# A graph layer with experts: source columns first, 91 early chunks, zero fills among the gathers

**Trace summary.** One profiled execution on the slowest core, in us unless ns is written; L12 is line 12 of the kernel. 1 busy time (PEld: TensorE's weight loads), 2 busy tenths in 40 slices (PEclk: granted clock), 3 DMA queues, 4 the chain that ended last, 5 costly groups with the idle time before them and its releaser, 6 DMA issues. The chain is left out here.

```text
span 3439.4 us, 60389 instructions
## 1 busy us (share of the span) xinstructions
PE 2788.5 (81%) x15009; PEld 2009.6 (58%) x15146; DVE 1966.5 (57%) x6832; ACT 1186.2 (34%) x2847; POOL 2143.5 (62%) x2204
## 2 busy tenths in 40 slices
PE   3664888888888888888888888868999999999650
PEld 3543544444455555555555555538899889888540
DVE  6993444444455555555555555555555555555598
ACT  2992222222222222222222222224444444444239
POOL 4576777777777777777777777734555555545300
PEclk8886999999999999999999999989999999999885
DMA  8867444444444444444444444434544544444477
GB/s 344 328 182 237 132 129 129 128 129 128 128 146 135 137 136 134 149 134 136 135 148 136 135 137 135 136 113 128 157 139 146 168 139 130 152 149 132 140 269 245
DMA packets 275801, 539.24 MB, mean 157 GB/s; under 512 B 46441, under 2 KB 184014, under 8 KB 271296
## 3 DMA queue, kind: packets, MB, share of 16 engines
q0 software_dynamic: 102912, 274.26, 28.0%
q1 hardware_dynamic: 169904, 224.40, 19.4%
q10 hardware_dynamic: 2832, 38.69, 2.7%
HBM read 413.04 MB, written 128.92 MB: 158 GB/s over the span
## 5 line engine op out<-in xcount | busy, mean ns | idle before, releaser
L1307 POOL DMA_INDIRECT work<-h_table,src_cols x1570 | 1488.0, 948 | 493.9 <-issue 467.0
L1685 PE MATMUL ps<-work 128*128 128x257 f32 x3322 | 1072.3, 405 | 274.9 <-DMA work<-h_table,src_cols 251.0
L1685 PEld LDWEIGHTS ps<-work 128*128 128x128 f32 x3322 | 554.0, 190 | 712.2 <-issue 495.0
L1327 DVE TENSOR_TENSOR work<-rel_cols,ps 128x1152 f32<-128x1152 f32 x196 | 251.1, 1282 | 878.2 <-PE ps L1685 878.1
L1558 PE MATMUL ps<-none_w,none 128*128 128x512 bf16 x1257 | 478.5, 381 | 0.0
L1824 POOL DMA_INDIRECT picked<-ys,places x232 | 249.2, 1074 | 364.2 <-DVE ys L1894 344.5
L1941 PEld LDWEIGHTS ps<-xst,work 128*128 128x128 f32 x3648 | 443.2, 192 | 27.9 <-issue 15.9
L1941 PE MATMUL ps<-xst,work 128*128 128x128 f32 x3648 | 447.0, 276 | 10.6 <-issue 9.9
L1948 PE MATMUL ps<-work,hid 128*128 128x256 f32 x1824 | 436.0, 382 | 1.7
L1805 ACT ACTIVATE hid<-ps,b_cols 128x128 f32<-128x128 f32 x912 | 315.7, 367 | 169.2 <-PE ps L1941 126.4
L1948 PEld LDWEIGHTS ps<-work,hid 128*128 128x128 f32 x1824 | 328.6, 190 | 47.2 <-ACT hid L1805 11.7
(11 more groups left out here) (297 smaller groups left out, 3837.5 us busy)
## 6 DMA issues: line engine op xcount, KB each, us to landing
work<-in_L_gnn_w_dram SPq DMA_DIRECT2D x128, 512.0 KB, 4.7
work<-h_table,src_cols POOLq DMA_INDIRECT x1570, 2.8
picked<-acc ACTq DMA_DIRECT2D x1, 25088.0 KB, 114.3
pk<-picked SPq DMA_DIRECT2D x13, 1792.0 KB, 10.5
m_base<-acc ACTq DMA_DIRECT2D x1, 12642.0 KB, 37.3
acc<-m_base SPq DMA_DIRECT2D x14, 903.0 KB, 6.1
x_beta<-xr_x SPq DMA_DIRECT2D x98, 128.0 KB, 1.9
pk<-x_beta SPq DMA_DIRECT2D x14, 896.0 KB, 6.2
```

The lines of the kernel that those rows point to most:

```text
L1307: pool.indirect_dma_start(out=got[:, c % RING, 0:D], out_offset=None, in_=h_table[:, :], in_offset=bass.IndirectOffsetOnAxis(ap=src_cols[: ...
L1327: nc.vector.tensor_tensor(hot[:, (2 * t + h) % HOTS, 0:b - a, :], rel_cols[:, a:b].unsqueeze(2).broadcast_to([P, b - a, P]), lanes.unsquee ...
L1685: mm = nc.tensor.matmul(ps_flat[:, bank(t, k, w[0])], hot[:, (2 * t + (k >= HALF)) % HOTS, k % HALF if k >= HALF else k, :], got[:, c % RI ...
```

**Old kernel.**

- time, median of 3 runs: 3444.21 us (3441.14 to 3444.36)
- profiled execution: 3441.13 us, span 3439.4 us
- granted TensorE clock, mean: 0.951
- PE, DVE, ACT, POOL busy: 2788.5, 1966.5, 1186.2, 2143.5 us
- first gather of the second stage: at 303.99 us

**Reference program.**

```python
deg_out = clip(segment_sum(ones, src), 1.0);  deg_in = clip(segment_sum(ones, dst), 1.0)
h = x * rsqrt(deg_out)[:, None]
m = segment_sum(h[src], dst) * rsqrt(deg_in)[:, None]
x1 = (m @ W_gc + b_gc) + (x @ W_res + b_res)
y = x1 + top-2 mixture of 64 experts(x1)          # capacity 1024, gelu, 256 -> 512 -> 256
z = batch norm(y) * gamma + beta
out = layernorm(x + z)
```

**Patch.** Rows of src and dst are loaded first, and the check of the order of dst is loaded by ACT in one overlapping transfer. The first stage turns the source columns ahead of everything else, so that the gathers of x wait for them alone. ACT takes two of VectorE's copies. The words that tell TensorE which bank a chunk goes to ("where") were made by GpSimd ahead of its first gather, and are now made by VectorE behind the scaling of x. 91 chunks instead of 64 go by way of x_ahead, from the 7th tile on. m_base is filled for 7 tiles only, which every load of a base then reads. The fill of picked leaves the front: the second stage does it in 14 pieces, one for every 7 tiles, issued by SP. In its loop VectorE makes the one-hots and the eviction in another order, and TensorE's two small matmuls for early chunks stand behind chunk 10 of a tile instead of chunk 6.

```diff
-AHEAD = 64
+AHEAD = 91
...
-                        act.dma_start(m_base.rearrange("(p n r) w -> p n (r w)", p=P, n=7),
-                                      acc[:, NT * AW - ZEROS:NT * AW].unsqueeze(1).broadcast_to([P, 7, ZEROS])).then_inc(base_out, 16)
-                        act.dma_start(picked.rearrange("(p n r) d -> p n (r d)", p=P, n=14),
-                                      acc[:, NT * AW - ZEROS:NT * AW - ZEROS + NT // 7 * D].unsqueeze(1)
-                                      .broadcast_to([P, 14, NT // 7 * D])).then_inc(zeros_out, 16)
+                        act.dma_start(by_lane(m_base)[:, 0:SET, :], acc3[:, NT - SET:NT, :]).then_inc(base_out, 16)
...
-                if not general:
-                    keep_ahead(0, 14)
-                sp.wait_ge(zeros_out, 16)
                 sp.wait_ge(base_out, 16)
                 sp.dma_start(acc3[:, QT[3]:NT - 1, 0:D],
                              x[QT[3] * P:(NT - 1) * P, :].rearrange("(t p) d -> p t d", p=P)).then_inc(x_in, 16)
                 sp.dma_start(acc3[0:LAST, NT - 1, 0:D], x[(NT - 1) * P:N, :]).then_inc(x_in, 16)
                 if not general:
-                    keep_ahead(14, AHEAD)
+                    keep_ahead(0, AHEAD)
...
-                pool.wait_ge(before_kept, 1)
-                pool.wait_ge(w, 2)
-                nc.gpsimd.tensor_tensor(lead[:, 0:NT], n_before[0:1, :], begun_at[:, :], ALU.subtract).then_inc(w, 1)
...
-                nc.gpsimd.tensor_copy(where[:, :], slot[:, :])
                 if not general:
-                    pool.wait_ge(v, 16)
+                    pool.wait_ge(v, V_COLS)
...
+                flat = ps[:, 0:4, :].rearrange("p b n -> p (b n)")
+                dve.wait_ge(src_turned, 1)
+                cols = step(nc.vector.tensor_copy(src_cols[:, 0:CH], flat[:, 0:CH]))
+                assert cols == V_COLS
...
+                dve.wait_ge(v, summed)
+                steps = step(nc.vector.tensor_tensor(slot[:, :], none_yet[:, :], slot[:, :], ALU.add))
+                dve.wait_ge(v, steps)
+                nc.vector.tensor_copy(where[:, :], slot[:, :])
...
+                nc.scalar.copy(dstf[:, :, :], rows_d[:, :, :]).then_inc(dst_kept, 1)
+                act.wait_ge(rel_turned, 1)
+                nc.scalar.copy(rel_cols[:, 0:CH], ps[:, 0:4, :].rearrange("p b n -> p (b n)")[:, 0:CH]).then_inc(rel_kept, 1)
                 act.wait_ge(halves_set, 1)
...
-                pe.wait_ge(v, 5)
+                pe.wait_ge(v, V_SRC)
+                for j in range(RJ):
+                    mm = nc.tensor.transpose(ps[:, j // 4, (j % 4) * P:(j % 4 + 1) * P], srcf[:, j, :], ident[:, :])
+                mm.then_inc(src_turned, 1)
+                pe.wait_ge(v, V_BEGINS)
...
-        PICK_AT = 6
+        PICK_AT = 10
...
                     sp.dma_start(acc3[:, q * SET:(q + 1) * SET, :],
-                                 by_lane(m_base)[:, q * SET:(q + 1) * SET, :]).then_inc(base_in[q % 2], 16)
+                                 by_lane(m_base)[:, bass.ds(unusual * (SET * (q + 1)), SET), :]).then_inc(base_in[q % 2], 16)
+
+                def clear_picked(q):
+                    rows = picked.rearrange("(p n r) d -> p n r d", p=P, n=SETS)[:, q, :, :]
+                    sp.dma_start(rows, got[:, RING, 0:D].unsqueeze(1).broadcast_to([P, TOP_K * SET, D])).then_inc(zeros_out, 16)
...
+                    if slot % SET == 2 and slot < NT:
+                        clear_picked(slot // SET)
...
-                    if slot + 1 < NT:
-                        one_hots(slot + 1, 1)
-                        one_hot_x(slot + 1)
...
+                    if slot + 1 < NT:
+                        one_hots(slot + 1, 1)
+                        one_hot_x(slot + 1)
+                    if within(slot - 1):
+                        evict(slot - 1)
+                        degree(slot - 1)
                     if among(slot + 3):
                         code_hots(slot + 3 - FIRST_AHEAD)
                     if among(slot + 2):
                         edge_factors(slot + 2 - FIRST_AHEAD)
-                    if within(slot - 1):
-                        evict(slot - 1)
-                        degree(slot - 1)
```

More of the change, by code:

```diff
@@ L32 @@
 FREE = 30
-AHEAD = 64
+AHEAD = 91
 AHEAD_AT = 8
 SUP = 128
+SET = 7
 TOP_K = 2
@@ L69, in gnn_layer @@
     ROW = AW
-    ZEROS = NT // 7 * AW
     PIECES = 16
@@ L73, in gnn_layer @@
     HI0 = 200
-    SORT_P = 125
-    SORT_W = E // SORT_P
-    assert E % SORT_P == 0 and D % P == 0 and H % P == 0 and NT < HI0 and CHP % (2 * PIECES) == 0
+    SORT_STEP = E // P
+    SORT_W = E - (P - 1) * SORT_STEP
+    assert SORT_W > SORT_STEP and D % P == 0 and H % P == 0 and NT < HI0 and CHP % (2 * PIECES) == 0
     SW = NB // 2
@@ L86, in gnn_layer @@
     x_ahead = nc.dram_tensor("x_ahead", [AHEAD * P, D], F32).ap()
-    m_base = nc.dram_tensor("m_base", [NPAD, AW], F32).ap()
+    m_base = nc.dram_tensor("m_base", [NPAD + SET * P, AW], F32).ap()
     with ExitStack() as ctx:
@@ L114, in gnn_layer @@
         flag_i = sb("flag_i", [1, 1], I32)
-        zeros = sb("zeros", [P, AW], F32)
         place_lo = sb("place_lo", [P, TOP_K], F32)
@@ L144, in sem2 @@
                     return nc.alloc_semaphore(name)
-                dchk = t2("dchk", [P, SORT_W + 1], I32)
-                viol = t2("viol", [P, SORT_W], F32)
+                dchk = t2("dchk", [P, SORT_W], I32)
+                viol = t2("viol", [P, SORT_W - 1], F32)
                 vmax = t2("vmax", [P, 1], F32)
@@ L168, in _ @@
                     def _(sp):
[L170 to L175, removed]
+                        full = (RJ - 1) * P
                         for rows, edges in ((rows_s, src), (rows_d, dst)):
-                            full = (RJ - 1) * P
                             sp.dma_start(rows[:, 0:RJ - 1, :],
                                          edges[0:full * P].rearrange("(j p e) -> p j e", p=P, e=P)).then_inc(rows_in, 16)
+                        sp.wait_ge(pads_set, 2)
+                        for rows, edges in ((rows_s, src), (rows_d, dst)):
                             sp.dma_start(rows[0:CH - 1 - full, RJ - 1, :],
@@ L187, in _ @@
                     def _(act):
+                        act.dma_start(dchk[:, :], bass.AP(dst.tensor, dst.offset, [[SORT_STEP, P], [1, SORT_W]])).then_inc(edges_in, 16)
                         act.wait_ge(zero_set, 1)
-                        act.wait_ge(rows_in, 96)
-                        act.dma_start(m_base.rearrange("(p n r) w -> p n (r w)", p=P, n=7),
-                                      acc[:, NT * AW - ZEROS:NT * AW].unsqueeze(1).broadcast_to([P, 7, ZEROS])).then_inc(base_out, 16)
@@ L193, in _ @@
-                        act.dma_start(picked.rearrange("(p n r) d -> p n (r d)", p=P, n=14),
-                                      acc[:, NT * AW - ZEROS:NT * AW - ZEROS + NT // 7 * D].unsqueeze(1)
-                                      .broadcast_to([P, 14, NT // 7 * D])).then_inc(zeros_out, 16)
+                        act.dma_start(by_lane(m_base)[:, 0:SET, :], acc3[:, NT - SET:NT, :]).then_inc(base_out, 16)
+                        act.wait_ge(edges_in, 16)
                     @block.vector
@@ L205, in _ @@
                         nc.vector.memset(ahead[:, :], 0.0).then_inc(pads_set, 1)
                         nc.vector.memset(behind[:, :], 0.0).then_inc(pads_set, 1)
[L207 to L210, removed]
+                        nc.vector.memset(acc3[:, NT - SET:NT, :], 0.0).then_inc(zero_set, 1)
@@ L211, in _ @@
+                        nc.vector.memset(ones[:, :], 1.0)
+                        dve.wait_ge(edges_in, 16)
+                        nc.vector.tensor_tensor(viol[:, :], dchk[:, 0:SORT_W - 1], dchk[:, 1:SORT_W], ALU.is_gt).then_inc(viol_set, 1)
                         dve.wait_ge(viol_set, 1)
-                        dve.wait_ge(pads_set, 7)
-                        nc.vector.tensor_reduce(vmax[0:SORT_P, :], viol[0:SORT_P, :], AX_X, ALU.max).then_inc(paced, 1)
+                        nc.vector.tensor_reduce(vmax[:, :], viol[:, :], AX_X, ALU.max).then_inc(paced, 1)
@@ L223, in _ @@
                         dve.wait_ge(paced, 4)
-                        dve.wait_ge(pads_set, 7)
+                        dve.wait_ge(pads_set, 4)
                         for part_of in ((slice(0, P), slice(0, RJ - 1)), (slice(0, CH - (RJ - 1) * P), slice(RJ - 1, RJ))):
@@ L261, in columns @@
                 columns_and_degrees(nc, x, h_table, rows_s, rows_d, rows_1, acc3, ident, ones, iota_f, src_cols, rel_cols,
-                                    tile_off, where, zeros_out, base_out, f_out, f_table, work, f_edge, f_lanes, x_ahead, early_x_in, early_f_in, ps, N=N, D=D, CH=CH, CL=CL, RJ=RJ, NT=NT,
+                                    tile_off, where, base_out, f_out, f_table, work, f_edge, f_lanes, x_ahead, early_x_in, early_f_in, ps, N=N, D=D, CH=CH, CL=CL, RJ=RJ, NT=NT,
                                     LAST=LAST, STEPS=STEPS, AW=AW, PIECES=PIECES, GROUPS=GROUPS, HI0=HI0, PER=PER, EARLY=EARLY,
```

(166 more changed lines are left out.)

24 lines of the change are left out of this document (removed).

**Forecast.** The prediction took two stretches in sequence as the bound: the first stage up to the last store of h_table, then the GpSimd-paced gather loop. 34 + 22 - 2 = 54 us gave 3390 us, range 3372 to 3412.

**After the run.** The kernel now needs 1.7% less time.

| | before | changed |
|---|---|---|
| time, median | 3443.45 us (3441.14 to 3444.36) | 3386.77 us (3382.05 to 3387.83) |
| ratio | | 0.9832, interval 0.9816 to 0.9847 |
| span of the profiled execution | 3439.4 us | 3380.3 us |
| granted TensorE clock, mean | 0.951 | 0.950 |

The account below looks back on a forecast made before the run.

Parts of the forecast that it names:

- The loop's term: Gather loop, paced by GpSimd: 27 gathers fewer at 1.26 us each take 34 us off.
- The first stage's end: First stage: stores of h_table, behind the last early chunk, begin near 240 instead of 262.2; first loop gather 22 us sooner.
- The terms of the gathers' end: First stage: 118 gathers at 1.64 us, 194 us, from source columns near 40, end near 235; histogram ends near 232.
- From the first store to the first gather: Between first stage and loop: a transfer time of 42 us that stays, so the first gather comes at 282 instead of 304.
- The fills: Zero fills, 114.3 us at the front and mostly hidden; in pieces of about 8 us they delay some landings, 2 us allowed.
- GpSimd's wait of 36.5 us for the ring of six: First stage: GpSimd's 36.5 us of waiting for the ring behind the zero fills goes.
- its way to the other side: Loop: every fill stops the gathers for all its time, 114 us back against 56, 3502 us; slower overall got 0.04.

**Why the prediction was right, and which of its terms missed.**

**The main cause.** The time fell by 56.7 us because one engine, GpSimd, paces two stretches one behind the other, and the change took 27 gathers out of the second without paying for them in the first. The gather loop became 33.1 us shorter (1969.5 to 1936.4 us from first to last gather, 1543 gathers instead of 1570), and the loop began 24.4 us sooner (first gather at 279.63 instead of 303.99 us). The rest of the kernel took 1164.3 us instead of 1165.9. With 91 early chunks put into the old kernel alone the loop became 34.4 us shorter, the first stage 32.7 us longer, and the time stayed (ratio 0.9998, interval 0.9988 to 1.0008). So the larger number is worth nothing until GpSimd has room for it in the first stage. That room is what the other parts of the change made: GpSimd began its gathers of x 37.8 us sooner (at 34.7 instead of 72.5 us; before, the source columns were ready at 50.4, but GpSimd made the bank words until 72.3) and no longer stood 36.5 us waiting for a buffer of the ring of six through which early chunks go to x_ahead. It paid for the 27 further gathers, about 1.70 us each, out of that, and still ended them 23.7 us sooner (at 235.2 instead of 258.9).

**The loop's term, 27 gathers at 1.26 us, 34 us.** Right: 33.1 us. A gather kept its 948 ns and 0.30 us of issue, and TensorE's wait for gathered rows fell from 251.0 to 221.1 us, so it had slack to spare. Going back to 64 chunks in the changed kernel made the loop 31.3 us longer, 1967.7 us against the 1969.5 of the old kernel with the same 1570 gathers; so the new order of VectorE's and TensorE's work in the loop, together with the fills, is worth about 2 us.

**The first stage's end, set by GpSimd's gathers of x by way of the stores of h_table.** The mechanism was right. When GpSimd's first gather was held back by 37.3 us in the changed kernel, with the histogram still ending early (229.1 us), the first store moved by 29.7 us and the loop's first gather by 29.9 us; the time was 3412.29 us. GpSimd gets part of the hold back, because a gather behind the histogram takes 0.95 us instead of 1.45. But the earlier histogram was needed too. With 64 early chunks in the changed kernel the gathers of x were over at 193.1 us, and the first store came 6.6 us behind the histogram's end (236.41 behind 229.80). By that lag, an estimate that no run tests, a histogram that still ended at 245.5 us would have held the first store until about 252 instead of 237.8, and about 14 of the 24.4 us would have been lost.

**The terms of the gathers' end.** The end of the gathers of x was put near 235 us, and they ended at 235.2; that close it was luck, as two misses cancel. GpSimd was to begin near 40 us and began at 34.7, because the edges were on the chip at 14.7 instead of 20.2 us and the columns stood ahead of the other work. A gather was priced at 1.64 us, and the 118 took 1.70 us each (34.7 to 235.2 us, 7 us more in all); only 8 of the 91 gathers for the ring ran behind VectorE's one-hots, where a gather takes 0.95 us, and 12 of 64 before. The histogram was to start 13 us sooner and end near 232; it ended at 227.0, 18.5 us sooner than before. By the lag of 6.6 us it let the stores go at about 233.6, 4 us ahead of the gathers; an end at 232 would have put the two about level. From the first store to the first gather it stayed 41.8 us, as assumed: the store is a transfer of 12.5 MB at about 330 GB/s in both kernels.

**The fills.** GpSimd's wait of 36.5 us for the ring of six was priced as gone, and it went. With the fill of picked alone put back in front, and the 15th early chunk's store waiting for it as before, it returned as 37.4 us, the loop's first gather came 25.8 us later, and the time rose to 3408.32 us. For the pieces in the loop the prediction allowed 2 us; its way to the other side was that each stops the gathers, 114 us. The loop took 1936.4 us with the 14 pieces (8.4 us each) and 1937.1 us without them: nothing, since GpSimd paces the loop and the DMA engines have room (0.43 to 0.47 busy before, 0.49 to 0.53 after).

**What wasn't foreseen.** Beside the gathers of x and the histogram, the first stage has a third leg that can end it, the 27 small gathers of edge factors. With only 64 early chunks in the changed kernel GpSimd was idle for 43 us ahead of them, the first one took 15.43 us, and the loop's first gather came 12.8 us later although the stores had begun 1.4 us sooner. VectorE scaled x from 233.63 to 250.78 us, the gather ran from 236.17 to 251.60. The Trainium skill, "SBUF — State Buffer", section "SBUF: two separate sides", says that while VectorE runs an operation in a two-port mode GpSimd can't write the descriptors of its transfers; the end of the stall just behind the end of the scaling agrees. But in the changed kernel the gathers ran beside the same scaling at 0.95 us each, and there the scaling took 20.47 us instead of 17.15; and no run here shows in which mode the scaling ran. So a lock is argued here and not shown, and why GpSimd lost once and not the other time stays open.

**What to carry to other kernels.**

Work that leaves a paced loop has to go to a place where the same engine has room: look first at what that engine waits for there, and try the move alone, as the sum can be nothing. A large fill costs the most where a short ring waits behind it, and cost nothing here in a stretch that another engine paces. When the stores of a stage are queued behind another engine's results, that engine's end sets their start, however early the data are ready; look also at how far behind it the next leg stands, as here it was 4 us.

**What was unexpected of the hardware.**

A gather of 128 rows takes GpSimd about 1.45 us while VectorE makes the histogram's one-hots (both inputs in SBUF) and 0.95 us when they are over. These are two neighbours of the changed kernel's timeline, at 223.65 and 225.49 us, and between them VectorE's last one-hot, which ends at 225.1 us:

```profile
223.65 1.53 POOL L645 DMA_INDIRECT work<-in_x_dram,src_cols  x1 [0.30 <-issue]
...
224.28 0.82 DVE L718 TENSOR_TENSOR work<-lo_b,values 128x1280 bf16<-128x1280 bf16 x1
...
225.49 0.94 POOL L645 DMA_INDIRECT work<-in_x_dram,src_cols  x1 [0.30 <-issue]
```

ScalarE and TensorE were still at the histogram until 226.2 and 226.9 us, so of the three only VectorE had stopped when the second gather began. In the gather loop, where VectorE's one-hots take one input from PSUM, a gather stays at 0.948 us; that the place of the inputs makes the difference is not shown, as the operations differ in type and shape too. And with 64 early chunks in the changed kernel a single gather that began amid back-to-back scalings took 15.43 us.
